# The transposition of the score maxima moved behind the projection of its half step, and ScalarE's copy of it behind ScalarE's own piece of that half step

## The chip, the cores and the metric

The kernel runs on one core of one Trainium2 chip, in one launch. The metric is the device time of that launch in microseconds (us). An execution under the profiler gives the trace from which all rows below are taken; times on engines are read from that one execution.

The engines by the names in the trace: PE is TensorE's matmul, PEld its weight load, DVE is VectorE, ACT ScalarE, POOL GpSimd, SP SyncE, which here only starts transfers.

## The reference

One decoder layer over `x` (32 sequences of 128 tokens of 128 features) with a context of the same shape:

```
x = x + self_attention(layernorm(x))            # one head; each query keeps its 32 largest scores
x = x + cross_attention(layernorm(x), ctx, ctx) # 16 heads of 8 features, plain softmax
x = x + ffn(layernorm(x))                       # 8 experts 128 -> 512 -> 128; a token goes to its best centroid
```

What matters here is the cross attention. Per sequence it has 16 heads; for each head the scores are 128 queries by 128 keys, `softmax(Q K^T / sqrt(8))` is taken over the keys, and the weights are multiplied with `V`:

```
scores = einsum('bhqd,bhkd->bhqk', Q, K) / sqrt(8)
weights = softmax(scores, axis=-1)
out = einsum('bhqk,bhkd->bhqd', weights, V)
```

## The kernel before

Everything is float32 except the transposed maxima, which are bfloat16 in two parts. The 32 sequences are worked on in 8 groups of 4. One pass of a software pipeline, `run(g)`, does cross attention for group `g`, and in between, for other groups, the stages around it: self attention for `g+3` (queries, keys, top 32 scores, values), context projection and the end of self attention for `g+2`, layer norm and expert affinities for `g-1`. After the passes comes the expert stage (39 tiles of 128 tokens), which the change does not touch.

A pass has eight **half steps**, `step(0)` to `step(7)`, two for each of the 4 sequences. The 16 heads of a sequence are 4 strips of 4 heads; a half step handles two strips. For each strip there are two kinds of scores:

- `s1` (line 1242): scores with the queries along the partitions, 128x512, into a half of `s1_bank`. VectorE takes the negated maximum over the keys (line 836, `neg_hmax`). It serves only to find the maxima of the next sequence.
- `s2` (line 1253): the same scores with the keys along the partitions, into `s2_bank`. The maxima have to be added along another axis, so they are transposed and then added by small matmuls (`s2_shift`, line 1258). ScalarE takes the exponential (line 1058, `exps`), and `pv` (line 1278) multiplies with `V`.

Between the two stand, once per sequence: VectorE splits the 16 maxima into two bfloat16 parts (lines 849 and 851, `hmax_parts`, semaphore `hmax_split`). TensorE transposes them (line 1266, `hmax_rows`) into a corner of the second half of `s1_bank`. ScalarE copies that out to `hmax_t` (a row with line 1049 and `hmax_t` as its output, `hmax_out`; semaphore `hmax_t_ready`). Because the corner lies in the second half of `s1_bank`, the `s1` of the second strip that comes after must wait for that copy:

```
if u == 1 and later(G * g + j, 1):
    pe.wait_ge(s["hmax_t_ready"], G * g + j)
```

`hmax_rows` and `hmax_out` belong to the odd half steps, 1, 3, 5 and 7, and prepare the next sequence.

Each engine runs its instructions in the order in which they are written. On TensorE a half step is: `hmax_rows` if it is odd, then a piece called `before()`, two `s2`, two `s1`, eight small matmuls of `s2_shift`, in even steps the transposition of the last sequence's output, a piece called `after()`, and the `pv` of both strips. On ScalarE it is: `hmax_out` if odd, its own `before()`, two exponentials, its `after()`, and in odd steps the copy of `pvt`. The pieces of the odd half steps are

| half step | TensorE `before()` | ScalarE `before()` |
|---|---|---|
| 1 | `cross_values`, line 1349, waits for `xk_ready` | `values`, lines 1134 and 1135, waits for that matmul |
| 3 | `attention`, line 1374, waits for `probs_t_ready` | `masked_keys(0)`, line 1074 |
| 5 | `self_values`, line 1406 | `masked_keys(1)`, line 1074 |
| 7 | nothing | `affinity_exp`, line 1183, waits for VectorE's `aff_max` (line 1013) |

Some are empty at the edges: the pieces for `g+2` in groups 6 and 7, those for `g+3` from group 5 on, `affinity_exp` in group 0. VectorE's and GpSimd's streams are written out by hand as well. VectorE mixes the maxima with the top-32 search (lines 824 and 828, 32 pairs per group in four rounds, `topk`), normalisation and layer norm statistics.

Of the kernel before, what the change touches and what calls it, by code (L numbers as in the profile page):

```python
# [6 lines left out]
def preln_decoder_kernel(nc, T, out):  # L7
# [34 lines left out]
    with ExitStack() as stack:  # L42
# [191 lines left out]
        def following(g, j, n):  # L234

            return g + (j + n) // G, (j + n) % G
# [800 lines left out]
        def _(act):  # L1037
# [8 lines left out]
            def evacuate(dst, bank, done, count, ready, bias=None):  # L1046
                act.wait_ge(s[done], count)
                if bias is None:
                    act.activation(dst, bank, ACT.Copy).then_inc(s[ready], 1)  # L1049
                else:  # L1050
                    act.activation(dst, bank, ACT.Identity, bias=bias_cols[:, bias:bias + 1]).then_inc(s[ready], 1)  # L1051

            def exps(g, j, u):
                q = 16 * g + 4 * j + u
                act.wait_ge(s["s2_done"], q + 1)
                if later(g, 1) or q >= 4:
                    act.wait_ge(s["pv_done"], q - 3)
                act.activation(weights[:, u, :], s2_bank[:, (u % 2) * GS:(u % 2 + 1) * GS], ACT.Exp,  # L1058
                               scale=HEAD_SCALE).then_inc(s["s2_exp"], 1)

            def hmax_out(g, j):
                n, i = G * g + j, j % 2
                if later(n, 2):
                    act.wait_ge(s["s2_done"], 4 * (n - 1))
                evacuate(hmax_t[:, i * 128:(i + 1) * 128], hmax_bank, "hmax_transposed", n + 1, "hmax_t_ready")
# [11 lines left out]
            def run(g):  # L1077
# [3 lines left out]
                def step(n, before, after):  # L1081

                    scores_first = isinstance(g, int) and g == 0 and n == 0
                    g1, j1 = following(g, n // 2, 1)
                    if n % 2 == 1 and has_c and g1 < NG:
                        hmax_out(g1, j1)
                    if not scores_first:
                        before()
                    if has_c:
                        exps(g, n // 2, n % 2 * 2)  # L1090
                        exps(g, n // 2, n % 2 * 2 + 1)
                    if scores_first:
                        before()
                    after()
                    if n % 2 == 1 and has_c:
                        evacuate(pvt[:, :], pvt_bank[:, 0:256], "pv_done", 16 * g + 4 * (n // 2) + 4, "pvt_ready")
# [91 lines left out]
                if before_cross(g):  # L1188
# [5 lines left out]
                    if g == -1:  # L1194
                        hmax_out(0, 0)
                        cross_queries()
                    return
                step(0, context, keys_and_weights)
                step(1, values, xn_out)
                step(2, queries, probs_out)  # L1200
                step(3, lambda: masked_keys(0), self_keys)
                step(4, scores_out, feats_out)
# [9 lines left out]
        def _(pe):  # L1212
# [20 lines left out]
            def s1(g, j, u):  # L1233
                q = 16 * g + 4 * j + u
                if later(g, 1) or q >= 2:
                    pe.wait_ge(s["s1_max"], q - 1)
                if j == 0 and u == 0:
                    pe.wait_ge(s["xq_ready"], g + 1)
                    pe.wait_ge(s["xk_masked"], G * (g + 1))
                if u == 1 and later(G * g + j, 1):  # L1240
                    pe.wait_ge(s["hmax_t_ready"], G * g + j)
                pe.matmul(s1_bank[:, (u % 2) * GS:(u % 2 + 1) * GS], natural(q_nat, g, j, strip(u)), masked(k_masked, g, j, strip(u)),  # L1242
                          start=True, stop=True).then_inc(s["s1_done"], 1)

            def s2(g, j, u):
                q = 16 * g + 4 * j + u
                if later(g, 1) or q >= 2:
                    pe.wait_ge(s["s2_exp"], q - 1)
                if u == 0:
                    pe.wait_ge(s["hmax_t_ready"], G * g + j + 1)  # L1250
                if j == 0 and u == 0:
                    pe.wait_ge(s["xq_masked"], G * (g + 1))
                pe.matmul(s2_bank[:, (u % 2) * GS:(u % 2 + 1) * GS], natural(k_nat, g, j, u), masked(q_masked, g, j, u),  # L1253
                          start=True, stop=False)

            def s2_shift(g, j, u):
                for i in range(4):
                    m = pe.matmul(s2_bank[:, (u % 2) * GS + i * S:(u % 2) * GS + (i + 1) * S],  # L1258
                                  head_sel[32 * u:32 * (u + 1), i, :],
                                  hmax_t[32 * u:32 * (u + 1), (j % 2) * 128:(j % 2 + 1) * 128], start=False, stop=i == 3)  # L1260
                m.then_inc(s["s2_done"], 1)

            def hmax_rows(g, j):
                n = G * g + j
                pe.wait_ge(s["hmax_split"], n + 1)
                pe.transpose(hmax_bank, hmax_parts[:, (j % 2) * 128:(j % 2 + 1) * 128], ident_bf[:, :])\
                  .then_inc(s["hmax_transposed"], 1)

            def pv(g, j, u):
                n = G * g + j  # L1270
                pe.wait_ge(s["s2_exp"], 4 * n + u + 1)
                if u == 0 and n >= 1:
                    pe.wait_ge(s["pvt_ready"], n)
                if u == 0 and j == 0:
                    pe.wait_ge(s["xv_ready"], 2 * (g + 1))
                for i in range(4):
                    block = (g % 3) * XV + (j * H // 2 + (u % 2) * G + i) * PAIR + (u // 2) * HC
                    m = pe.matmul(pvt_bank[32 * i:32 * (i + 1), (u % 2) * S:(u % 2 + 1) * S], xv[:, block:block + 32],  # L1278
                                  weights[:, u, i * S:(i + 1) * S], start=u == 0, stop=u == 3)
                m.then_inc(s["pv_done"], 1)  # L1280

            def attended_rows(g, j):
                n = G * g + j
                pe.wait_ge(s["pvt_ready"], n + 1)
                if n >= 1:
                    pe.wait_ge(s["attended_ready"], n)
                if j == 2 and g >= 1:
                    pe.wait_ge(s["aff_ready"], g)
                for i in range(2):
                    m = pe.transpose(att_bank[:, i * S:(i + 1) * S], pvt[:, i * S:(i + 1) * S], ident[:, :])  # L1290
                m.then_inc(s["att_transposed"], 1)

            def run(g):
# [3 lines left out]
                def step(n, before, after):  # L1297

                    scores_first = isinstance(g, int) and g == 0 and n == 0
                    j, u = n // 2, n % 2 * 2
                    g1, j1 = following(g, j, 1)
                    if has_c and u == 2 and g1 < NG:
                        hmax_rows(g1, j1)
                    if not scores_first:
                        before()
                    if has_c:
                        s2(g, j, u)
                        s2(g, j, u + 1)  # L1310
                    if scores_first:
                        before()
                    g2, j2 = following(g, j, 1 + u // 2)
                    if has_c and g2 < NG:
                        for w in (2 - u, 3 - u):
                            s1(g2, j2, w)
                    if has_c:
                        s2_shift(g, j, u)
                        s2_shift(g, j, u + 1)
                    if u == 0 and has_c and G * g + j > 0:  # L1320
                        attended_rows((G * g + j - 1) // G, (j - 1) % G)
                    if n == 0 and g == NG:
                        attended_rows(NG - 1, G - 1)
                    after()
                    if has_c:
                        pv(g, j, u)
                    if has_c:
                        pv(g, j, u + 1)
# [121 lines left out]
                if before_cross(g):  # L1450
# [9 lines left out]
                    if g == -1:  # L1460
# [6 lines left out]
                        for u in range(2):  # L1467
                            s1(0, 1, u)
                    return
                step(0, context, cross_keys)  # L1470
                step(1, cross_values, xn_rows)
                if isinstance(g, int) and g == -3:

# [4 lines left out]
                      .then_inc(s["wvo_done"], 1)  # L1478
                expert_bias(0)
                step(2, queries, probs_rows)  # L1480
                step(3, attention, self_keys)
                expert_bias(1)
# [39 lines left out]
```

## Time and profile before

| | us |
|---|---|
| median of 3 runs | 487.68 |
| lowest and highest run | 485.59, 493.64 |
| the profiled execution's own time | 489.07 |
| its span, first to last instruction | 486.9 |
| PE busy in it | 376.5 (77%) |
| DVE busy | 310.1 (64%) |
| ACT busy | 238.3 (49%) |
| POOL busy | 253.6 (52%) |

The busy time of an engine is the sum over its instructions. Each row of the sequence of instructions begins with its start and its duration in us, then engine, line, operation, output and inputs, shape, and a count if several like it were merged. In square brackets stands how long the engine was idle before it, and what ended that. Float32 matmuls appear as two passes each.

The 32 transpositions of maxima start at 67.6 us (the first, before the passes with cross attention) to 326.0 us (the last).

### The profile page before, as it was taken

How to read it: one execution, taken by the hardware profiler on the slowest of the kernel's cores; microseconds unless marked ns; L12 is line 12 of the kernel's file. 1: busy time of each engine (PE TensorE's matmuls, PEld its weight loads, DVE VectorE, ACT ScalarE, POOL GpSimd, SP SyncE). 2: the span in 40 equal slices, each digit the busy share in tenths (PEclk: the TensorE clock that was granted, in tenths of full speed). 3: DMA queues.
4: the chain of work that ended last, by engine and by line, in shares of the span. 5: the costliest groups of instructions: out<-in, count | busy, mean ns of one | idle time of the engine just before them, and what ended most of it. 6: DMA issues, size and time to landing. Idle time of an engine off the chain costs nothing. (4 is left out here: it accounts for less than half of the span.)

```text
span 486.9 us, 10893 instructions
## 1 busy us (share of the span) xinstructions
PE 376.5 (77%) x3453; PEld 245.1 (50%) x3454; DVE 310.1 (64%) x1194; ACT 238.3 (49%) x497; POOL 253.6 (52%) x319
## 2 busy tenths in 40 slices
PE   1757778978988988889898989897204988888870
PEld 1435424544544545545544545454204878778770
DVE  2376946697897897887878464452493545555550
ACT  1143613657666566666665534342043655555540
POOL 6933550135663863764647434444404477777771
PEclk9996955999999999999999799997555899999996
DMA  5010107500003001020011000100202132222220
GB/s 133 24 44 0 46 0 224 165 3 22 2 2 88 2 21 48 3 67 2 1 46 46 25 21 2 45 1 7 83 1 55 45 82 70 73 76 69 71 64 0
DMA packets 23949, 21.67 MB, mean 45 GB/s; under 512 B 3443, under 2 KB 20983, under 8 KB 23904
## 3 DMA queue, kind: packets, MB, share of 16 engines
q1 hardware_dynamic: 19488, 13.52, 9.3%
q0 software_dynamic: 3120, 7.30, 5.5%
q8 instruction: 25, 0.41, 0.4%
q10 hardware_dynamic: 1296, 0.28, 0.3%
q14 instruction: 20, 0.16, 0.1%
HBM read 14.73 MB, written 6.82 MB: 44 GB/s over the span
## 5 line engine op out<-in xcount | busy, mean ns | idle before, releaser
L836 DVE TENSOR_REDUCE neg_hmax<-s_bank 128x4 f32<-128x512 f32 x128 | 82.2, 684 | 49.8 <-PE s_bank L1242 49.5
L1058 ACT ACTIVATE weights<-s_bank 128x512 f32<-128x512 f32 x128 | 69.5, 595 | 70.3 <-PE s_bank L1258 64.1
L1242 PE MATMUL s_bank<-k_room,q_room 32*128 32x512 f32 x256 | 83.8, 669 | 3.2 <-DVE neg_hmax L836 3.2
L695 POOL TENSOR_TENSOR x<-x_bv,attended 128x128 f32<-128x128 f32 x32 | 14.6, 457 | 121.3 <-DVE attended L863 121.3
L1253 PE MATMUL s_bank<-q_room,k_room 32*128 32x512 f32 x256 | 73.9, 654 | 0.0
L524 POOL DMA_INDIRECT q_room<-routed_rows,gather_idx x39 | 38.2, 979 | 38.4 <-DVE scatter_idx L361 22.8
L1278 PE MATMUL pvt_bank<-weights,xv 128*32 128x128 f32 x1024 | 49.8, 288 | 10.3 <-ACT weights L1058 8.6
L455 DVE TENSOR_TENSOR q_room<-s_bank,b_cols 128x512 f32<-128x512 f32 x39 | 27.0, 691 | 41.5 <-PE s_bank L429 41.5
L528 POOL DMA_INDIRECT out<-x_in,scatter_idx x39 | 39.5, 1012 | 15.8 <-issue 12.5
L429 PE MATMUL s_bank<-k_room,self_room 128*128 128x128 f32 x312 | 44.5, 287 | 0.0
L1278 PEld LDWEIGHTS pvt_bank<-weights,xv 128*32 128x32 f32 x1024 | 21.7, 110 | 44.0 <-ACT weights L1058 40.5
L618 POOL TENSOR_TENSOR rstd<-var_eps,minus_half 128x4 f32<-128x4 f32 x24 | 24.4, 1018 | 32.2 <-DVE var_eps L614 31.5
L429 PEld LDWEIGHTS s_bank<-k_room,self_room 128*128 128x128 f32 x312 | 39.7, 199 | 0.4
L487 ACT ACTIVATE self_room<-w 128x512 f32 x39 | 24.6, 630 | 28.7 <-PE s_bank L429 23.9
L1258 PEld LDWEIGHTS s_bank<-hmax_t,head_sel 32*128 32x128 bf16 x512 | 20.4, 94 | 30.0 <-issue 28.5
L828 DVE MATCH_REPLACE8 self_room<-best,self_room 128x128 f32<-128x128 f32 x128 | 33.8, 274 | 0.0
L824 DVE MAX8 best<-self_room 128x8 f32<-128x128 f32 x128 | 27.6, 277 | 9.5 <-ACT self_room L1049 9.5
L493 ACT ACTIVATE q_room<-q_room 128x512 f32<-128x512 f32 x39 | 24.6, 630 | 12.5 <-DVE q_room L455 10.2
L1242 PEld LDWEIGHTS s_bank<-k_room,q_room 32*128 32x128 f32 x256 | 24.4, 190 | 9.4 <-issue 5.1
L421 PE MATMUL cross_bank<-ident,q_room 128*128 128x128 f32 x39 | 12.7, 326 | 18.5 <-DMA q_room<-routed_rows,gather_idx 18.4
L689 POOL TENSOR_SCALAR q_room<-q_room,head_mask 128x512 f32<-128x512 f32 x32 | 22.2, 695 | 8.3 <-ACT q_room L1051 8.3
L1258 PE MATMUL s_bank<-hmax_t,head_sel 32*128 32x128 bf16 x512 | 26.1, 218 | 0.0
(183 smaller groups left out, 783.8 us busy)
## 6 DMA issues: line engine op xcount, KB each, us to landing
routed_rows<-pay SPq DMA_DIRECT2D x8, 520.0 KB, 3.3
w<-in_w SPq DMA_DIRECT2D x16, 256.0 KB, 5.2
x_in<-in_x SPq DMA_DIRECT2D x8, 256.0 KB, 3.1
ctx_in<-in_ctx SPq DMA_DIRECT2D x8, 256.0 KB, 3.3
q_room<-routed_rows,gather_idx POOLq DMA_INDIRECT x39, 2.8
out<-x_in,scatter_idx POOLq DMA_INDIRECT x39, 2.3
x_in<-in_b SPq DMA_DIRECT2D x1, 512.0 KB, 4.8
xwk_t<-in_xwk_t ACTq DMA_DIRECT2D x1, 64.0 KB, 2.8
```

The lines of the kernel that those rows point to most:

```text
L429: m = pe.matmul(s1_bank[:, (k % 2) * F + c * 128:(k % 2) * F + (c + 1) * 128], ffn_w1[k % 2][:, c * 128:(c + 1) * 128], ffn_row_t[k % 2], ...
L455: dve.tensor_tensor(by_chunk(ffn_hid[k % 2]), by_chunk(s1_bank[:, (k % 2) * F:(k % 2 + 1) * F]), spread(at(b1_cols, e * FC, FC).rearrange( ...
L524: pool.indirect_dma_start(out=ffn_row[k], out_offset=None, in_=rows, in_offset=bass.IndirectOffsetOnAxis(ap=gather_idx[:, t:t + 1].bitcast ...
L528: pool.indirect_dma_start(out=out_rows, out_offset=bass.IndirectOffsetOnAxis(ap=scatter_idx[:, old:old + 1].bitcast(U32), axis=0), in_=ffn ...
L824: dve.max(best8[:, b, r, :], at(src, b * S, S)).then_inc(s["topk_step"], 1)
L828: dve.match_replace(at(left, b * S, S), best8[:, b, r, :], at(src, b * S, S), TAKEN)\
L836: dve.tensor_reduce(neg_hmax[:, first:first + 4], bank.rearrange("p (h k) -> p h k", k=S), AX.X, ALU.max, negate=True).then_inc(s["s1_max" ...
L1058: act.activation(weights[:, u, :], s2_bank[:, (u % 2) * GS:(u % 2 + 1) * GS], ACT.Exp, scale=HEAD_SCALE).then_inc(s["s2_exp"], 1)
L1242: pe.matmul(s1_bank[:, (u % 2) * GS:(u % 2 + 1) * GS], natural(q_nat, g, j, strip(u)), masked(k_masked, g, j, strip(u)), start=True, stop= ...
L1253: pe.matmul(s2_bank[:, (u % 2) * GS:(u % 2 + 1) * GS], natural(k_nat, g, j, u), masked(q_masked, g, j, u), start=True, stop=False)
L1258: m = pe.matmul(s2_bank[:, (u % 2) * GS + i * S:(u % 2) * GS + (i + 1) * S], head_sel[32 * u:32 * (u + 1), i, :], hmax_t[32 * u:32 * (u + ...
L1278: m = pe.matmul(pvt_bank[32 * i:32 * (i + 1), (u % 2) * S:(u % 2 + 1) * S], xv[:, block:block + 32], weights[:, u, i * S:(i + 1) * S], sta ...
```

## The change

The two lines `hmax_rows` and `hmax_out` move behind `before()` in their half step. Nothing is added or removed, on any engine. The order on VectorE, GpSimd and SyncE stays as it is.

```diff
@@ ScalarE, step(n, before, after)
                     scores_first = isinstance(g, int) and g == 0 and n == 0
                     g1, j1 = following(g, n // 2, 1)
+                    if not scores_first:
+                        before()
                     if n % 2 == 1 and has_c and g1 < NG:
                         hmax_out(g1, j1)
-                    if not scores_first:
-                        before()
                     if has_c:
                         exps(g, n // 2, n % 2 * 2)
                         exps(g, n // 2, n % 2 * 2 + 1)
@@ TensorE, step(n, before, after)
                     scores_first = isinstance(g, int) and g == 0 and n == 0
                     j, u = n // 2, n % 2 * 2
                     g1, j1 = following(g, j, 1)
+                    if not scores_first:
+                        before()
                     if has_c and u == 2 and g1 < NG:
                         hmax_rows(g1, j1)
-                    if not scores_first:
-                        before()
                     if has_c:
                         s2(g, j, u)
                         s2(g, j, u + 1)
```

TensorE's order in half step 3 of a group (line 1374 is `attention`), before:

```order
L1278 MATMUL pvt_bank<-weights,xv 32x128 x8
L1266 MATMUL s_bank<-ident_bf,hmax_parts 128x128
L1374 MATMUL cross_bank<-v,self_room 128x128 x4
L1253 MATMUL s_bank<-q_room,k_room 128x512 x2
L1242 MATMUL s_bank<-k_room,q_room 128x512 x2
L1258 MATMUL s_bank<-hmax_t,head_sel 128x128 x8
```

and now:

```order
L1278 MATMUL pvt_bank<-weights,xv 32x128 x8
L1374 MATMUL cross_bank<-v,self_room 128x128 x4
L1266 MATMUL s_bank<-ident_bf,hmax_parts 128x128
L1253 MATMUL s_bank<-q_room,k_room 128x512 x2
L1242 MATMUL s_bank<-k_room,q_room 128x512 x2
L1258 MATMUL s_bank<-hmax_t,head_sel 128x128 x8
```

The transposition of the maxima stood ahead of four matmuls and now stands right ahead of the scores. Half steps 1 and 5 change in the same way (lines 1349 and 1406); half step 7 has no such piece on TensorE and keeps its order.

ScalarE's order around half step 1 (line 1124 is the exponential of self attention from half step 0, lines 1134 and 1135 the two copies of `values`), before:

```order
L1051 ACTIVATE k_room<-cross_bank,bias_cols 128x512
L1124 ACTIVATE self_room<-self_room,neg_max 128x128 x4
L1049 ACTIVATE hmax_t<-s_bank 128x128
L1134 ACTIVATE xv<-cross_bank 128x32x8
L1135 ACTIVATE xv<-cross_bank 128x32x8
L1058 ACTIVATE weights<-s_bank 128x512 x2
```

and now:

```order
L1051 ACTIVATE k_room<-cross_bank,bias_cols 128x512
L1124 ACTIVATE self_room<-self_room,neg_max 128x128 x4
L1134 ACTIVATE xv<-cross_bank 128x32x8
L1135 ACTIVATE xv<-cross_bank 128x32x8
L1049 ACTIVATE hmax_t<-s_bank 128x128
L1058 ACTIVATE weights<-s_bank 128x512 x2
```

The copy of the maxima stood ahead of the two copies of `values` and now stands behind them. In half step 7 it moves behind `affinity_exp` in the same way, in half steps 3 and 5 behind one `masked_keys`.

## Rows read from the trace of the kernel before

**Rows 1.** The page: busy us and share of each engine, instructions.

```profile
PE 376.5 (77%) x3453; PEld 245.1 (50%) x3454; DVE 310.1 (64%) x1194; ACT 238.3 (49%) x497; POOL 253.6 (52%) x319
```

**Rows 2.** Stretches: length, then busy us and instructions of each engine.

```profile
149.77:183.91 34.14, 30.14 (x336) 17.07 (x337) 29.14 (x128) 21.49 (x45) 19.99 (x25) 1.00 0.12 34
...
281.13:311.01 29.88, 26.35 (x312) 14.79 (x312) 15.79 (x50) 11.99 (x26) 14.11 (x21) 1.00 0.06 20
```

**Rows 3.** Waits of the whole run: total us, times, longest.

```profile
PE s_bank L1266 <- DVE hmax_parts L851: 11.1, 13, 1.6
```

**Rows 4.** Waits of VectorE from 149 to 183.5 us.

```profile
DVE neg_hmax L836 <- PE s_bank L1242: 4.3, 4, 1.9
```

**Rows 5.** Sequence of instructions, group 2, end of half step 0 and half step 1.

```profile
147.69 0.69 ACT L1051 ACTIVATE k_room<-cross_bank,bias_cols 128x512 f32<-128x512 f32 x1 [0.22 <-PE cross_bank L1222]
148.28 1.26 ACT L1124 ACTIVATE self_room<-self_room,neg_max 128x128 f32<-128x128 f32 x4
149.77 0.23 PE L1266 MATMUL s_bank<-ident_bf,hmax_parts 128*128 128x128 bf16 x1 [1.61 <-DVE hmax_parts L851]
150.88 0.70 PE L1253 MATMUL s_bank<-q_room,k_room 32*128 32x512 f32 x2
151.05 0.40 ACT L1134 ACTIVATE xv<-cross_bank 128x256 f32<-128x256 f32 x1 [0.67 <-PE cross_bank L1349]
151.34 0.39 ACT L1135 ACTIVATE xv<-cross_bank 128x256 f32<-128x256 f32 x1
152.26 1.08 ACT L1058 ACTIVATE weights<-s_bank 128x512 f32<-128x512 f32 x2 [0.54 <-PE s_bank L1258]
```

**Rows 6.** The same, group 2, half step 3 and the start of 4.

```profile
157.90 0.23 PE L1266 MATMUL s_bank<-ident_bf,hmax_parts 128*128 128x128 bf16 x1
159.06 0.70 PE L1253 MATMUL s_bank<-q_room,k_room 32*128 32x512 f32 x2
160.44 1.09 ACT L1058 ACTIVATE weights<-s_bank 128x512 f32<-128x512 f32 x2 [1.33 <-PE s_bank L1258]
...
162.25 1.16 PE L1387 MATMUL self_bank<-self_room 128*128 128x128 f32 x8 [0.20 <-ACT self_room L1051]
```

**Rows 7.** The same, group 2, half step 5.

```profile
167.04 0.23 PE L1266 MATMUL s_bank<-ident_bf,hmax_parts 128*128 128x128 bf16 x1 [0.75 <-DVE hmax_parts L851]
169.33 1.29 DVE L836 TENSOR_REDUCE neg_hmax<-s_bank 128x4 f32<-128x512 f32 x2
```

**Rows 8.** The same, group 2, half step 7.

```profile
174.80 0.23 PE L1266 MATMUL s_bank<-ident_bf,hmax_parts 128*128 128x128 bf16 x1
174.96 0.70 PE L1253 MATMUL s_bank<-q_room,k_room 32*128 32x512 f32 x2
175.13 0.28 ACT L1049 ACTIVATE hmax_t<-s_bank 128x128 bf16<-128x128 bf16 x1 [0.31 <-PE s_bank L1266]
175.37 0.20 ACT L1183 ACTIVATE aff_exp<-aff_max 128x4 f32<-128x4 f32 x1
175.51 0.70 PE L1242 MATMUL s_bank<-k_room,q_room 32*128 32x512 f32 x2
176.05 0.59 PE L1242 MATMUL s_bank<-k_room,q_room 32*128 32x512 f32 x1
176.05 0.27 PE L1258 MATMUL s_bank<-hmax_t,head_sel 32*128 32x128 bf16 x3
176.74 1.08 ACT L1058 ACTIVATE weights<-s_bank 128x512 f32<-128x512 f32 x2 [1.17 <-PE s_bank L1258]
```

**Rows 9.** The same, group 0, half step 1.

```profile
83.64 0.40 ACT L1134 ACTIVATE xv<-cross_bank 128x256 f32<-128x256 f32 x1 [0.80 <-PE cross_bank L1349]
84.91 1.09 ACT L1058 ACTIVATE weights<-s_bank 128x512 f32<-128x512 f32 x2 [0.59 <-PE s_bank L1258]
```

**Rows 10.** The same, group 5, half step 1.

```profile
251.67 0.40 ACT L1134 ACTIVATE xv<-cross_bank 128x256 f32<-128x256 f32 x1
253.02 1.08 ACT L1058 ACTIVATE weights<-s_bank 128x512 f32<-128x512 f32 x2 [0.67 <-PE s_bank L1258]
```

## The prediction

> **What bounds the kernel now.** I read the page first. TensorE is busiest with 376.5 us, VectorE has 310.1 [rows 1]. The stretches split that by stage. From one transposition of maxima in half step 1 to the next, in the middle of the run, a group takes 34.14 us. TensorE is busy for 30.14 of them and VectorE for 29.14; in group 6, where the pieces for later groups have run out, it is 29.88 us with 26.35 and 15.79 [rows 2]. So in the middle two engines are both nearly full, and neither alone is the bound.
>
> The waits say where they are not full. TensorE waits for the maxima to be split 13 times, 11.1 us in all [rows 3]. These waits are what the change can fill, so 11.1 us is the most that it can give. VectorE's waits for scores come to 4.3 us in the four times that it waits within a group, 1.9 of them in one [rows 4]. The rest of that group it has no gap before its maxima. In half step 5 its maxima begin without any idle time before them [rows 7]. An earlier score matmul there gives VectorE nothing.
>
> The third view is the sequence of instructions in the odd half steps. Half step 7 is the model for the new order, since there the transposition already stands right ahead of the scores [rows 8]. The scores start 0.16 us behind it (174.80, 174.96). The `s1` of the second strip has to wait for ScalarE's copy: it starts at 175.51, 0.10 behind the copy's end (175.13 + 0.28) and 0.54 behind its neighbours. Its second pass ends at 176.05 + 0.59 = 176.64. The shifts behind it end at 176.32 by their own row, yet the exponentials start at 176.74, 0.10 after the `s1`. They wait for the later of the two. So from transposition to exponentials it is 1.94 us, and from the first score to exponentials 1.78. In half step 3, where four matmuls cover the copy, that last distance is only 160.44 - 159.06 = 1.38 [rows 6]. The change removes that cover, and costs the exponentials 0.40 us wherever it does.
>
> **The change part by part.** It removes and adds no instruction and no transfer. 32 transpositions are in the program; the first stands outside the half steps, so 31 move in the text, and the seven in half step 7 keep their place on TensorE. SP and POOL issue nothing in the moved code, and no queue is passed.
>
> *Half step 3, six groups.* TensorE does not wait for the maxima here: the row at 157.90 shows no idle time. Nothing is filled. `attention` is issued for about 1.06 us (the scores start 1.16 behind the transposition, less 0.10). It would start at 157.9, the transposition follows at 159.0, the scores at 159.2 (0.1 later), the exponentials 1.94 behind the transposition at 160.93, against 160.44: 0.5 later. Behind them on ScalarE the keys of self attention are copied (line 1051), and TensorE waits for that copy before its next piece (162.25, idle 0.20) [rows 6]. So the 0.5 reaches half step 4. I count the other five groups like this one. Six groups give **+3.0 us**. Ends: 0.1 each, if the lateness of the scores alone counts (0.6), and 3.0.
>
> *Half step 1.* In group 2 TensorE is idle for 1.61 us before the transposition at 149.77 [rows 5]. `cross_values` needs the keys' copy, which ends at 148.38, so it would run from about 148.45 to 149.5, inside that gap. The scores then start at 149.93 instead of 150.88, 0.95 us earlier. But the copy of the maxima now stands behind `values`. ScalarE is in the exponentials of self attention until 148.28 + 1.26 = 149.54, so `values` start at about 149.66, and the next copy can start 0.57 behind them (the second is 0.29 behind the first, and takes 0.39 less an overlap of some 0.11). That puts it at 150.23, its end at 150.51, the `s1` of the second strip at 150.62, and the exponentials 1.23 behind that (175.51 to 176.74 [rows 8]) at 151.85: 0.4 earlier than 152.26. This is where the change gains, 0.4 and not 0.95.
> It is the gain without the lateness that half step 7 brings (next item). That delays the keys' copy and the exponentials of self attention by 0.4, and with them everything in the working above: the gain is then 0. I take 0 for groups 2 and 3.
> In group 0 ScalarE copies `values` at 83.64, after the same matmuls as now. With 0.57 the maxima's copy starts at 84.21 and ends at 84.49, the `s1` follows at 84.60, exponentials at 85.83 against 84.91 [rows 9]: +0.9. In group 5 `values` start at 251.67 [rows 10]; without the copy before them (0.26 long) at about 251.6, limited by the matmuls. The same chain gives 253.8 against 253.02: +0.8. Groups 1 and 4 stand between the filled and the middle groups; I take half of group 0's or 5's price as an estimate, +0.4 each. Sum **+2.5 us**; ends: -1.6 for groups 1 to 4 with +1.7 for the others, about 0, and +3.5.
>
> *Half step 5, six groups (five with a piece on TensorE).* TensorE was idle for 0.75 before the transposition [rows 7]. `self_values` fill that and reach 0.35 beyond. The scores come about 0.6 earlier and the exponentials 0.2 earlier. `masked_keys`, 0.71 us long, fit into ScalarE's own wait. The next link is VectorE's maxima, which had no idle time before them. They start when VectorE is free, as before: **0**. The cover is the top-32 search; where it is gone (group 5) TensorE has no piece to move either.
>
> *Half step 7, six groups with `affinity_exp` (1 to 6).* ScalarE's copy at 175.13 moves behind `affinity_exp`, which waits for VectorE and starts at 175.37. The copy would start near 175.57, 0.44 later, and so would the second `s1` and the exponentials [rows 8]. VectorE is in its search and notices nothing. In groups 1 to 4 I have spent this lateness in half step 1. In group 6 VectorE is busy for 15.79 of 29.88 us [rows 2] and covers nothing: **+0.4**. Group 5 I count at nothing, because its transposition comes long after the split.
>
> *Sum.* 3.0 + 2.5 + 0 + 0.4 = 5.9 us. Not all can add up: VectorE gets its scores of half step 1 up to 0.95 earlier in four groups, and starts the saturated half of the group by a chain that I followed on ScalarE alone. I take off 0.2 for each of the five groups that have that half, so **+5 us**. On the profiled execution's 489.07 us that is 494.1. That execution was 1.4 above the median of the three runs, so on the median it is 487.68 + 5 = **492.7 us**. By the low ends the sum is 0.6 + 0 - 1.0 + 0.4, no change at all; by the high ones 3.0 + 3.5 + 0.4 = 6.9.
>
> **The rivals.**
> *TensorE's gaps are what counts, and filling them shortens the run.* For it: 77% busy against 64% [rows 1], and 11.1 us of waits that move under useful matmuls. Its price: at most 11.1, less the step-1 waits that stay because the keys arrive late; with 9.5 of them it is 478 us. Against it: VectorE has no gap in half step 5, where the waits recur, and only 4.3 us in a group. Against it too is the copy that loses its cover. [...] Chance 0.05.
>
> *The gain of half step 1 outweighs.* If lateness from half step 7 is absorbed by VectorE's chain, groups 1 to 4 gain 0.4 each in half step 1 and half step 3 passes on only part of its 0.5 (say 0.2): 1.2 - 1.6 + 1.7 + 0.4 = +1.7, or 489; by the lowest ends 486.5. It is not told from no change. Chance 0.30.
>
> *Every odd half step pays.* Its place is the `s1` that waits for the copy, in 24 half steps of groups 0 to 5 and one of group 6. If each delay of exponentials passes down the chain, `pv` and the next half step's projection, in half step 5 too, the price is 25 x 0.45 = 11 us: 499. It decides from the point where VectorE shows idle time before its maxima in half steps 5 and 6, so that it no longer hides ScalarE's lateness. In half step 5 the exponentials would come 0.2 earlier, which speaks against it. Chance 0.08.
>
> **How the numbers follow.** The forecast (+4 to +7) has 0.57. A measurement of this kernel can tell about 2%, 9.8 us, from no change. Faster by over 2% (below 477.9) needs all of the first rival: 0.02. Slower by over 2% (above 497.4) is most of the third, and what runs as scattered as 485.59 to 493.64 add: 0.07. Within: 0.91. The range takes in the second rival and the low ends (486) less a scatter of 1.5, and reaches 498: 484.5 to 498.
>
> **What would show it.** In half step 3 no wait before the transposition, and exponentials 1.9 us behind it, 0.5 later against the previous half step. In half step 1 of group 2 `cross_values` ahead of the transposition, TensorE's wait for the split shrunk to some 0.2, VectorE's wait of 1.9 to about 1. TensorE's waits for the split in all below 3 us instead of 11.1. Half step 5 with the maxima on VectorE still without a gap. The middle group 34.1 + 0.5 = 34.6 us long. I am wrong if the middle group is shorter than 34.1, or if the second `s1` isn't what the exponentials wait for.

## The result and the profile after

| | us |
|---|---|
| changed kernel, median of 14 runs | 489.56 (487.63 to 490.08) |
| kernel before, median of 14 runs beside them | 487.45 (484.99 to 493.64) |
| ratio, 95% interval | 1.0057 (1.0041 to 1.0074) |
| profiled execution, its own time | 489.8 |
| its span | 487.8 |

The change makes the kernel slower by 0.57%, 2.8 us (2.0 to 3.6). The two medians by themselves differ by 2.1 us. That is less than 2%, but clear of the scatter. The forecast was +5 us; sign and range hold, the size was too large. The forecast's own marks do not all hold, as follows.

Waits of the whole run (total us, times, longest), in the kernel before, beside the row of [rows 3]:

```profile
DVE neg_hmax L836 <- PE s_bank L1242: 49.5, 38, 4.7
ACT weights L1058 <- PE s_bank L1258: 64.1, 63, 1.9
```

and in the changed kernel:

```profile
PE s_bank L1266 <- DVE hmax_parts L851: 1.5, 3, 0.7
DVE neg_hmax L836 <- PE s_bank L1242: 52.2, 47, 4.7
ACT weights L1058 <- PE s_bank L1258: 70.3, 63, 2.0
```

TensorE's waits for the split are gone, 1.5 us instead of 11.1. Other waits grew: ScalarE's for the shifts from 64.1 to 70.3, VectorE's for scores from 49.5 to 52.2. In half step 1 of group 2 VectorE's wait of 1.9 became two of 0.91 and 0.32, and its maxima in half step 5 still begin without a gap, both as forecast.

Busy time in two stretches of the changed kernel, group 2 with the start of group 3, and group 6, against [rows 2] (same columns):

```profile
151.20:185.16 33.96, 32.01 (x338) 17.16 (x337) 28.81 (x128) 21.23 (x46) 19.94 (x25) 1.00 0.11 33
282.61:312.83 30.22, 26.67 (x312) 14.59 (x313) 16.26 (x50) 11.91 (x26) 14.08 (x21) 1.00 0.06 19
```

The middle group is 33.96 us long, 0.18 shorter than before. I had said 34.6, and that I would be wrong below 34.1; by this mark the prediction is wrong for the middle groups. Group 6 is 0.34 longer, as forecast. TensorE is busy for 32.01 us of the middle group instead of 30.14, though it has no instruction more.

The sequence of instructions in group 2 of the changed kernel, half step 1 (for [rows 5]), half step 3 (for [rows 6]), half step 5 (for [rows 7]) and half step 7 (for [rows 8]):

```profile
149.45 0.69 ACT L1051 ACTIVATE k_room<-cross_bank,bias_cols 128x512 f32<-128x512 f32 x1 [0.22 <-PE cross_bank L1222]
150.04 1.26 ACT L1124 ACTIVATE self_room<-self_room,neg_max 128x128 f32<-128x128 f32 x4
151.20 0.23 PE L1266 MATMUL s_bank<-ident_bf,hmax_parts 128*128 128x128 bf16 x1
151.36 0.70 PE L1253 MATMUL s_bank<-q_room,k_room 32*128 32x512 f32 x2
151.45 0.40 ACT L1134 ACTIVATE xv<-cross_bank 128x256 f32<-128x256 f32 x1
152.00 0.28 ACT L1049 ACTIVATE hmax_t<-s_bank 128x128 bf16<-128x128 bf16 x1
152.93 0.59 PE L1242 MATMUL s_bank<-k_room,q_room 32*128 32x512 f32 x1
153.62 1.08 ACT L1058 ACTIVATE weights<-s_bank 128x512 f32<-128x512 f32 x2 [1.33 <-PE s_bank L1258]
...
160.30 0.22 PE L1266 MATMUL s_bank<-ident_bf,hmax_parts 128*128 128x128 bf16 x1
160.45 0.70 PE L1253 MATMUL s_bank<-q_room,k_room 32*128 32x512 f32 x2
162.23 1.09 ACT L1058 ACTIVATE weights<-s_bank 128x512 f32<-128x512 f32 x2 [1.33 <-PE s_bank L1258]
163.97 1.16 PE L1387 MATMUL self_bank<-self_room 128*128 128x128 f32 x8 [0.18 <-ACT self_room L1051]
...
168.93 0.22 PE L1266 MATMUL s_bank<-ident_bf,hmax_parts 128*128 128x128 bf16 x1
170.59 1.28 DVE L836 TENSOR_REDUCE neg_hmax<-s_bank 128x4 f32<-128x512 f32 x2
...
176.06 0.23 PE L1266 MATMUL s_bank<-ident_bf,hmax_parts 128*128 128x128 bf16 x1
176.73 0.26 ACT L1049 ACTIVATE hmax_t<-s_bank 128x128 bf16<-128x128 bf16 x1
178.32 1.08 ACT L1058 ACTIVATE weights<-s_bank 128x512 f32<-128x512 f32 x2 [1.33 <-PE s_bank L1258]
```

In half step 1 `cross_values` (line 1349) run inside TensorE's old wait, ScalarE's copy starts 0.80 behind the transposition (0.33 before), and the exponentials start 0.10 after the last pass of the second `s1` (152.93 + 0.59 = 153.52). In half step 3 the exponentials are 1.93 behind the transposition, as predicted from half step 7. In half step 7 the copy (176.73) is 0.67 behind the transposition (176.06) instead of 0.33.

The most useful reading is how much later the exponentials of each half step start than in the kernel before. In each kernel the time is counted from its first exponentials (77.09 before, 77.59 now), in us:

| group | step 0 | 1 | 2 | 3 | 4 | 5 | 6 | 7 |
|---|---|---|---|---|---|---|---|---|
| 0 | 0.00 | 0.75 | 0.76 | 1.19 | 1.11 | 0.71 | 0.70 | 0.65 |
| 1 | 0.65 | 1.04 | 1.03 | 1.47 | 1.40 | 1.01 | 1.01 | 1.26 |
| 2 | 1.26 | 0.86 | 0.85 | 1.29 | 1.22 | 0.83 | 0.83 | 1.08 |
| 3 | 1.08 | 0.68 | 0.68 | 1.11 | 1.04 | 0.65 | 0.64 | 0.90 |
| 4 | 0.90 | 0.93 | 0.93 | 1.36 | 1.28 | 0.90 | 0.89 | 1.15 |

Half step 3 loses 0.43 in each of these groups, as predicted. Half step 5 gives 0.39 back in each. The prediction had 0.2 of that for the exponentials of half step 5, but counted on none of it to carry on.

**The step that failed** is thus "so the 0.5 reaches half step 4", with six groups' 3.0 us put into the sum. The exponentials of half step 4 are late, but the group does not become longer by it. The reason lies in VectorE's cast of the maxima and a multiply on GpSimd (line 626, the end of the layer norm for `xn2`). First the kernel before, then the changed one:

```profile
165.70 1.04 POOL L626 TENSOR_TENSOR xn<-centred,rstd 128x512 f32<-128x512 f32 x1
165.85 0.92 DVE L849 CAST hmax_parts<-neg_hmax 128x16 bf16<-128x16 f32 x1
```

```profile
167.09 1.04 POOL L626 TENSOR_TENSOR xn<-centred,rstd 128x512 f32<-128x512 f32 x1
167.57 0.59 DVE L849 CAST hmax_parts<-neg_hmax 128x16 bf16<-128x16 f32 x1
```

This cast lasts 0.17 us in 26 of its 32 places, but 0.9 in half step 4 of groups 0 to 5. In groups 0 to 4 it ends 0.03 after GpSimd's multiply (166.77 and 166.74; 168.16 and 168.13 in the changed kernel); in group 5 it ends 0.02 after the subtraction that stands before the multiply (line 622). When the cast starts later it is only shorter. The multiply hangs on layer norm statistics of `x1`, those on the `attention` matmuls, and these do not start later in the new order: counted from the exponentials of half step 2 (156.33 before, 157.68 now) they start at 1.67 before and 1.63 now, the multiply at 9.37 and 9.41. So a cover for ScalarE's lateness existed that I had not seen.

Two places where it acts have to be told apart. On TensorE the multiply makes the wait of 0.75 in half step 5 of the kernel before [rows 7]. In the changed kernel `self_values` and the lateness fill that wait: the row at 168.93 shows no idle time, and the exponentials come 4.41 behind those of half step 4 instead of 4.80. On VectorE the end of the cast stays with the multiply, and this is what sets the length of the group, since in half step 6 TensorE waits for a VectorE copy that comes later (`aff`, line 995). Before:

```profile
173.28 0.41 PE L1290 MATMUL att_bank<-ident,pvt 128*128 128x128 f32 x2 [0.90 <-DVE aff L995]
```

and now:

```profile
174.53 0.41 PE L1290 MATMUL att_bank<-ident,pvt 128*128 128x128 f32 x2 [0.82 <-DVE aff L995]
```

Counted from the exponentials of half step 2, that copy starts at 16.62 before and at 16.52 now.

### The profile page after: what moved, and what is told of

Its sections match the earlier page's. It is cut to its first block and busy times, and to the rows that moved or that the text cites. A ratio compares the mean times of both kernels' runs of the same rounds, so it can differ in the third digit from the quotient of the medians.

```text
span 487.8 us, 10893 instructions
## 1 busy us (share of the span) xinstructions
PE 385.2 (79%) x3453; PEld 242.9 (50%) x3454; DVE 310.3 (64%) x1194; ACT 237.6 (49%) x497; POOL 253.1 (52%) x319
## 5 line engine op out<-in xcount | busy, mean ns | idle before, releaser
L836 DVE TENSOR_REDUCE neg_hmax<-s_bank 128x4 f32<-128x512 f32 x128 | 83.1, 685 | 52.5 <-PE s_bank L1242 52.2
L1058 ACT ACTIVATE weights<-s_bank 128x512 f32<-128x512 f32 x128 | 69.5, 595 | 76.4 <-PE s_bank L1258 70.3
L1242 PE MATMUL s_bank<-k_room,q_room 32*128 32x512 f32 x256 | 97.4, 664 | 3.2 <-DVE neg_hmax L836 3.2
L1242 PEld LDWEIGHTS s_bank<-k_room,q_room 32*128 32x128 f32 x256 | 28.9, 189 | 18.8 <-issue 14.6
```

The lines of the kernel that those rows point to most:

```text
L836: dve.tensor_reduce(neg_hmax[:, first:first + 4], bank.rearrange("p (h k) -> p h k", k=S), AX.X, ALU.max, negate=True).then_inc(s["s1_max" ...
```

## The experiments

Theory 1 is the prediction: half step 3's lateness passes on. Theory 2: it is hidden behind that multiply. Both say that the exponentials are late because of the second `s1`, which waits for ScalarE's copy. Runs e1 to e8 and e10 to e12 are timed in five rounds. A ratio is the time over that of the kernel before, with its 95% interval. "Line" is what the trace shows in the form of the table above: how much later the exponentials start than in the kernel before.

**e1, half step 3 alone**

```diff
+                    late = n in (3,)
+                    if late and not scores_first:
+                        before()
                     (hmax_rows or hmax_out)
-                    if not scores_first:
+                    if not late and not scores_first:
                         before()
```

> Only half step 3 has the new order (TensorE and ScalarE), the others the old one. As predicted (theory 1, the exponentials' lateness of half step 3 passes down the chain): 6 x 0.5 = +3 us, ratio 1.006, and every pass from group 0 to 4 is 0.5 us longer. Theory 2, from the changed kernel's trace (VectorE's cast in half step 5 ends with GpSimd's multiply for xn2 and hides the lateness, since that multiply hangs on the attention matmuls, which do not start later): exponentials 0.44 later in half steps 3 and 4 and back to nothing from half step 5 on; passes of groups 0 to 4 as long as before, group 5 0.4 longer; in all +0.5 us, ratio 1.001.

Measured: ratio 0.9998 (0.9977 to 1.0018), against 1.006 by theory 1. Line of group 2: 0.06 in half steps 0 to 2, 0.50, 0.42, 0.11, 0.11, 0.10. Its multiply and cast in group 2:

```profile
166.29 1.04 POOL L626 TENSOR_TENSOR xn<-centred,rstd 128x512 f32<-128x512 f32 x1
166.76 0.60 DVE L849 CAST hmax_parts<-neg_hmax 128x16 bf16<-128x16 f32 x1
```

Counted from each run's first exponentials the multiply starts within 0.11 of before, the cast 0.43 later and 0.32 shorter. TensorE's wait in half step 5 is 0.43 instead of 0.75. Group 5 does not become longer either (28.36; 28.48 in e10, at the same full clock), where theory 2 had 0.4. Theory 1 falls.

**e2, half step 1 alone.** The same edit with `late = n in (1,)`.

> Only half step 1 has the new order. Both theories: exponentials about 0.8 later in groups 0 and 5, 0.4 in group 1, and 0.4 to 0.6 earlier in groups 2 to 4, more than in the changed kernel if lateness from half step 7 spoils that gain there. Sum about +0.4 us, ratio 1.001. If the gain of groups 2 to 4 is 0.4 as in the changed kernel, half step 7 does not matter to it.

Measured: 0.9997 (0.9977 to 1.0018). In the trace half step 1 adds 0.62, 0.38, -0.40, -0.42, 0.03 and 0.82 in groups 0 to 5. The gain in groups 2 and 3 is the same 0.40 as in the changed kernel, where half step 7 is late. Middle groups last 33.74 here and 33.96 there. So half step 7's lateness does not spoil the gain. That it adds the 0.22 beside it is argued, since half steps 3 and 5 differ too. The 0.62 of group 0 is about what e9 shows there without any edit (0.61).

**e3, ScalarE alone.** The edit with `late = n in (1, 3, 5, 7)` on ScalarE only.

> ScalarE alone has the new order, TensorE the old one. If the second s1, which waits for ScalarE's copy, is what makes the exponentials late, half step 1 now loses in every group: values wait for their matmuls, the copy follows 0.57 us behind, exponentials +0.9 to +1.0 in groups 0 to 5; half steps 3 and 5 nothing; half step 7 +0.33, of which groups 5 and 6 keep it. Sum +6 to +6.6 us, ratio 1.013. If ScalarE's order does not matter, ratio 1.000.

Measured: 1.0171 (1.0123 to 1.0219). Groups 1 to 4 are 1.29, 0.96, 0.95 and 0.95 longer, half steps 3 and 5 add nothing, half step 7 adds 0.33. Without TensorE's part, ScalarE's part costs 8 us by the times (6.0 to 10.7); the trace's groups add up to about 7, with group 5 taken against e10.

**e4, TensorE alone.** The same on TensorE only.

> TensorE alone has the new order, ScalarE copies the maxima first as before. Half step 1: copy 0.33 behind the transposition, exponentials +0.5 in group 0, 0 in group 1, -0.5 in groups 2 to 4, +0.5 in group 5; half step 3 +0.44, half step 7 nothing. Theory 1: half step 3 passes on, sum about +2.5, ratio 1.005. Theory 2: it is given back in half step 5, sum about -0.3, ratio 0.999.

Measured: 0.9934 (0.9907 to 0.9962), faster than the kernel before. Line of group 2: -0.21, then -0.77, -0.77, -0.33, -0.41, -0.79, -0.80, -0.87. Half step 1 gains 0.56, half step 3 loses 0.44 and half step 5 gives 0.38 back. Half step 1 cost 0.1 in group 0 and 0.3 in group 5 where I had 0.5 each. The sign of the whole change thus hangs on ScalarE's part.

**e5, GpSimd's multiply moved away from the cast**

```diff
@@ GpSimd, run(g)
-                    norm_apply(pool, 1, e, x1[:, :], centred[:, :], xn2[:, :], "xn2_ready")
+                    (its subtraction only)
                 if has_c:
                     add_attended(g, 1)
                     mask_queries(e - 1, 2)
+                if has_e:
+                    (its multiply, which makes xn2 ready)
```

> The old order on TensorE and ScalarE; on GpSimd the last multiply of xn2's layer norm (1.04 us) moves behind add_attended(g, 1) and mask_queries, so that it no longer runs beside VectorE's cast of half step 5. If the cast lasts 0.92 us because of that multiply: cast 0.17 in all 32 places, passes of groups 0 to 5 about 0.7 us shorter, sum -4 us, ratio 0.991. If the cast is slow for another reason, or VectorE is not the bound there: ratio 1.000.

Measured: 0.9921 (0.9886 to 0.9956). The same place in group 2:

```profile
165.42 0.17 DVE L854 CAST hmax_parts<-neg_hmax 128x16 bf16<-128x16 f32 x1
165.86 0.23 PE L1271 MATMUL s_bank<-ident_bf,hmax_parts 128*128 128x128 bf16 x1
167.47 1.04 POOL L629 TENSOR_TENSOR xn<-centred,rstd 128x512 f32<-128x512 f32 x1
```

The cast is 0.17 long in 31 of 32 places. The 32nd, 0.91 long at 261.80, lies in group 5 beside the subtraction, which this edit leaves where it was. Groups 0 to 4 gain 0.74 to 0.76 each between half steps 4 and 5. TensorE's wait of 0.75 before the transposition is gone. The edit also lets GpSimd go on to `add_attended` sooner, but that starts 0.08 behind the end of a VectorE instruction (line 863 in the kernel before) in both kernels, so its earlier start follows from VectorE's. The multiply was what held the cast, and the cast was on the path.

**e6, the changed kernel with e5's edit**

> The changed kernel, with the same move of GpSimd's multiply as e5. If that multiply is what gives half step 3's lateness back in half step 5, then without it the lateness stays: against e5 this is the change's own 2.8 us plus 5 x 0.44, together 5 us slower, ratio to the kernel before about 1.001. If half step 3's lateness is given back by something else, it is e5 plus 2.8 us: ratio 0.997.

Measured: 1.0000 (0.9964 to 1.0036). Group by group this is 0.95, 1.03, 0.24, 0.24 and 0.66 longer than e5, for groups 0 to 4. The change by itself made them 0.65, 0.61, -0.18, -0.18 and 0.25 longer. With the multiply out of the way the change costs 0.42 more in each of groups 1 to 4, the size of half step 3's lateness. The place is not the exponentials of half step 5, though. In group 2:

```profile
168.75 0.22 PE L1274 MATMUL s_bank<-ident_bf,hmax_parts 128*128 128x128 bf16 x1
170.67 1.09 ACT L1063 ACTIVATE weights<-s_bank 128x512 f32<-128x512 f32 x2 [1.33 <-PE s_bank L1266]
174.03 0.41 PE L1298 MATMUL att_bank<-ident,pvt 128*128 128x128 f32 x2 [0.50 <-DVE aff L1000]
```

They come 4.41 behind those of half step 4, just as in the changed kernel: there TensorE sets them, with the multiply beside the cast or without it. What differs is VectorE. Counted from the exponentials of half step 2 the cast ends 0.36 later than in e5, and `aff`, for which TensorE waits in half step 6 (0.50 here), is copied 0.33 later than in e5 (16.21 against 15.88). With the multiply in its old place the change makes that copy 0.10 earlier. The difference, 0.43, is the cover. This bears theory 2 out for the length of the group. A kernel with e5's edit and half step 3 alone in the new order would show it by itself, and was not run.

**e7, half step 7 alone.** The edit with `late = n in (7,)`; on TensorE nothing stands there to move.

> Only half step 7 has the new order. ScalarE's copy behind affinity_exp: exponentials 0.25 to 0.33 later in groups 1 to 6. As predicted, VectorE hides it in half step 7 and it is spent in the next half step 1; in this kernel half step 1 has its old order, in which TensorE waits for the split, so in groups 1 to 4 it is hidden there and only groups 5 and 6 keep it: +0.7 us, ratio 1.001. Rival: it passes on in every group, +1.7 us, ratio 1.0035.

Measured: 1.0041 (1.0006 to 1.0075). Line: +0.33 in half step 7 and 0.34 back in the next half step 1 in groups 2 to 4. Three latenesses are kept, those of half step 7 in groups 4, 5 and 6: group 4's passes into group 5, where half step 1 does not take it back. That is about 1.0 us in all (a ratio of 1.0020), between my 0.7 and the rival's 1.7. The times only say between 0.3 and 3.7 us.

**e8, a version from the findings.** e5's edit, and on TensorE alone `late = n == 1 and 1 <= g <= 4`.

> A version meant to beat both: e5's GpSimd order, and on TensorE the new order only in half step 1 of groups 1 to 4; ScalarE copies the maxima first, as before. From e4 the half step 1 gives 0.1, 0.6, 0.6 and 0.5 us in groups 1 to 4, 1.8 together; with e5's 4: sum -6 us, ratio 0.988. If the two overlap (both shorten the way to VectorE's maxima), nearer to 0.991.

Measured: 0.9845 (0.9808 to 0.9882), median 479.83 beside 487.69. It beats both kernels. Middle groups, by their exponentials, last 32.85 us against 34.14: 0.74 from the multiply and 0.56 from half step 1, which add up.

**e9, the kernel before once more, one execution**

> The kernel before once more, unchanged, for its profile. In the first profile TensorE's clock is at its lower level for some 5 us of group 5, and the half steps there last 2.2 and 0.5 us longer than in most other profiles. If that comes and goes between executions, group 5 is shorter here (28.4 to 29 us against 31.2) with the same marks elsewhere; then part of the difference between single profiles is that. If it belongs to the kernel before, it is there again.

Measured: groups 1 to 4 within 0.01 us of the first profile, group 5 29.92 us long instead of 31.19, group 0 36.55 instead of 35.94, all of the latter at its half step 1. The lower clock in group 5 is there again, but for less time (granted clock 0.72 from 268 to 274 us, where the first profile has 0.50), so the length lies between the two values that I had.

**e10, TensorE's half step 1 of groups 1 to 4 alone**

> The old order but for one thing: on TensorE, in half step 1 of groups 1 to 4, cross_values stand ahead of the transposition. ScalarE as before. From e4: exponentials of half step 1 0.1, 0.6, 0.6, 0.5 us earlier in groups 1 to 4 and kept to the end: -1.8 us, ratio 0.996. If only the combination with GpSimd's later multiply pays: 1.000.

Measured: 0.9952 (0.9935 to 0.9968). Groups 1 to 4 gain 0.11, 0.54, 0.55 and 0.47.

**e11, the changed kernel with the shifts ahead of the second `s1`**

```diff
@@ TensorE, step(n, before, after), odd half steps
                         s1(g2, j2, 2 - u)
-                        s1(g2, j2, 3 - u)
                     s2_shift(g, j, u)
                     s2_shift(g, j, u + 1)
+                        s1(g2, j2, 3 - u)
```

> The changed kernel, with the eight small matmuls of s2_shift ahead of the second s1 in odd half steps. If the exponentials are late because they wait for that s1 (matmuls end in order), half step 3's exponentials come 1.55 behind the transposition instead of 1.93, so the +0.44 of half step 3 against the kernel before falls to about 0.05; half steps 1 and 7 gain 0.4 to 0.7 too. VectorE's second maximum comes about 0.4 later in return. Exponentials in group 2 up to 0.5 earlier than in the changed kernel; time between the kernel before and 1 us less than the changed one: ratio 0.998 to 1.004. If they wait for the shifts themselves or for something else, the distance stays at 1.93.

Measured: 1.0115 (1.0068 to 1.0163), slower than the changed kernel; my range ended at 1.004. The mechanism shows, though. Half step 3 of group 2:

```profile
162.54 0.22 PE L1266 MATMUL s_bank<-ident_bf,hmax_parts 128*128 128x128 bf16 x1
162.69 0.70 PE L1253 MATMUL s_bank<-q_room,k_room 32*128 32x512 f32 x2
164.07 1.08 ACT L1058 ACTIVATE weights<-s_bank 128x512 f32<-128x512 f32 x2 [0.94 <-PE s_bank L1258]
164.20 0.59 PE L1242 MATMUL s_bank<-k_room,q_room 32*128 32x512 f32 x1
164.72 1.12 PE L1222 MATMUL self_bank<-self_room,wk_t 128*128 128x512 f32 x2
```

The exponentials are 1.53 behind the transposition instead of 1.93. They now start before the last pass of the second `s1`, so it was this `s1` that they waited for in the changed kernel. But it no longer runs beside its three neighbours, and the next piece starts 2.03 behind the scores (162.69 to 164.72) instead of 1.61 (160.45 to 162.06 in the changed kernel). Half steps 4 and 6 pay 0.7 for it in groups 1 to 4. These groups are 34.06 long, 0.10 more than in the changed kernel; that is not enough for the 5.6 us measured. Group 0 of this profile is 3.4 longer than before, with a lower clock in it (0.71 from 107 to 113 us, 1.00 before). How much of the ratio is due to that stays open.

**e12, e8 with e11's edit in groups 6 and 7**

> e8 with the shifts ahead of the second s1 in the odd half steps of groups 6 and 7, where TensorE and ScalarE alone set the pace. If the wait of the exponentials for the second s1 is on the path there: exponentials 0.4 earlier in 7 half steps, up to -2.8 us, ratio 0.979. The s1 now runs where pv wants TensorE, so part of it may be lost: 0.982. If that wait is not on the path: as e8, 0.9845.

Measured: 0.9863 (0.9832 to 0.9893), not to be told from e8. In the trace six odd half steps there come 0.39 earlier than in e8, half step 6 of group 6 comes 0.71 later, and group 6 lasts 29.04 instead of 29.89. These 1.6 us are lost again in half step 6 of group 7, which comes 1.54 later than in e8 in a stretch with a lower clock (0.72 from 320 to 326 us, 1.00 in e8). Whether the edit or chance lowers the clock there stays open.

## Why the prediction was partly right

By groups, in us. "Predicted" is each group's terms in the prediction's working; "shown" is the change of its length, from its first exponentials to those of the next group, changed against before. For group 5 both first profiles had a lower clock, so its length is taken from e6 (29.79, new order) and e10 (28.48, old order in that group), both at full clock; e8 (28.47) beside e10 says that the multiply does not matter there.

| group | 0 | 1 | 2 | 3 | 4 | 5 | 6 | sum |
|---|---|---|---|---|---|---|---|---|
| predicted | 1.4 | 0.9 | 0.5 | 0.5 | 0.9 | 1.3 | 0.4 | 5.9 |
| shown | 0.65 | 0.61 | -0.18 | -0.18 | 0.25 | 1.31 | 0.34 | 2.8 |

The 2.8 agrees with the 2.8 of the runs, though this is in part luck: the interval of the runs is 2.0 to 3.6, and group 0 is uncertain by some 0.6, since e9 differs by that much from the first profile of the same kernel.

*Half step 3, +3.0.* The delay of 0.5 was right (0.43), its way was wrong, and this is the term that failed. e1 finds none of the 3 us (its interval reaches 0.9): in its old order half step 5 takes the delay out of TensorE's wait, which is 0.43 instead of 0.75. In the changed kernel VectorE decides the length of the group, and its cast ends with GpSimd's multiply whether it starts late or not. e6 takes that cover away, and each middle group costs 0.42 more. My argument for half step 5, that VectorE had no idle time before its maxima, was true of the row and not of the engine: 0.75 of its busy time was a cast that stood still beside a GpSimd instruction. "Busy" was a wait.

*Half step 1, +2.5 with half step 7's share.* e2 shows +0.62, +0.38, -0.40, -0.42, +0.03, +0.82. The chain `values`, copy, second `s1`, exponentials held (the copy 0.55 behind `values`, I had 0.57). What I took away for half step 7 was wrong: the gain of 0.4 stays. (The high end of this term, +3.5, does not come out of its parts, 1.7 and 4 x 0.4, which make 3.3.)

*Half step 7, +0.4 for group 6.* 0.34 there. In groups 1 to 4 there is 0.22 next to the gain and not in its place (e2 against the changed kernel, which differ in half steps 3 and 5 too). With half step 1 in its old order it is hidden in groups 2 to 4, since TensorE waits there anyway (e7). Group 5, counted at nothing from a profile with a low clock, pays about 0.3.

*Half step 5, 0.* VectorE's maxima begin without a gap, as I had said. That these are held up by the multiply, and so do not pass half step 3's delay on, is what I missed.

*The rivals.* TensorE's occupancy was no guide in the new order as a whole: 9.6 us of its waits went and the kernel got slower. In e4 and e10 waits of the same kind, shortened without ScalarE's part, did give 3.2 and 2.3 us; in e4's trace the gain comes in half step 1. The second rival, "the gain of half step 1 outweighs", had the mechanism more nearly: half step 3 passes next to nothing on, and the 0.4 of groups 2 and 3 stays. Its sum of +1.7 is too low because groups 1 and 4 do not gain the 0.4. The rival "every odd half step pays" did not come about. The 8 us of e3 are near its 11, but there half steps 3 and 5 add nothing. The taking off of 1 us in my sum had no row behind it; it went the right way by luck.

## What to carry to other kernels

Filling an engine's wait is worth only what the next link makes of it: here the piece filled in covered another engine's copy, and in its new place covers nothing. Test the parts of an edit one engine at a time, since the two halves of this one had opposite signs (0.9934 and 1.0171). Before calling an engine saturated, compare its instructions with their like elsewhere. One that took 0.92 us here and 0.17 in other places was mostly a wait. Removing it was worth 0.74 us in each middle group, the good half of the reordering 0.55 (0.9921 and 0.9952 by themselves, 0.9845 together).

## What the runs showed of the hardware

A small VectorE cast (128x16, float32 to bfloat16) that starts while GpSimd runs a 128x512 multiply ends 0.03 us after it. It is 0.92 long when it starts 0.15 into the multiply (before), 0.60 and 0.59 at 0.47 and 0.48 (e1, changed kernel), and 0.17 when the multiply stands elsewhere (e5). Beside the subtraction of the same size in group 5 it is the same: 0.91 long when it starts 0.16 into it, 0.81 at 0.26. The Trainium skill, page "GPSIMD Engine Reference", section "Specifications", says that GpSimd's SBUF interfaces are shared with VectorE, with contention for VectorE's instructions in a 2-port performance mode or with two inputs in SBUF. The trace agrees that the two engines contend; no run here shows in which mode the cast is. What the rows add is the price: the cast lasts until GpSimd's instruction is over, however short it is by itself.

Four score matmuls on separate quarters of the rows take 1.14 us together where none of them waits (half step 2 of group 2 in the changed kernel, 156.30 to 157.44), and matmuls behind them signal no earlier than those ahead. The shifts' own rows end at 176.32 in [rows 8], but the exponentials wait until the `s1` ahead of them ends at 176.64; with the `s1` behind the shifts (e11) they start 0.4 earlier. The Trainium skill says the same on its page "TensorE: Matmul & The Clock Gate", section "The mechanism": matmuls start and end in program order. The trace agrees, and this case shows the price when one of them has a wait of its own: the 0.4 us.

TensorE's clock fell for a few us in group 5 in some executions. Stretches of the first profile of the kernel before (the first two rows), of the changed kernel and of e7 (the last column but two is the granted clock as a share of full speed):

```profile
262.00:268.00 6.00, 4.96 (x59) 2.79 (x51) 4.95 (x17) 3.17 (x7) 5.12 (x8) 0.96 0.19 56
268.00:274.00 6.00, 6.00 (x44) 3.86 (x44) 2.13 (x7) 3.34 (x7) 2.48 (x4) 0.50 0.01 3
```

```profile
256.00:262.00 6.00, 5.80 (x61) 3.65 (x62) 5.26 (x29) 3.25 (x7) 1.03 (x2) 0.72 0.01 3
```

```profile
262.00:268.00 6.00, 4.96 (x61) 2.73 (x58) 4.91 (x18) 3.01 (x7) 5.18 (x7) 1.00 0.26 89
```

0.50 is the lower of its two levels, 1.2 GHz, and the group is up to 2.7 us longer with such a stretch in it (31.19 against 28.48 in e10). TensorE was busy for 4.96 us of the 6 ahead of the fall, and for the same 4.96 in e7, where the clock stayed up. Two single profiles can differ by that, as much as the effect studied, which is why the table by groups takes group 5 from other profiles.
